# Late weights loaded in parts behind the second chunk's stack; statistics in two steps; centred tokens on GpSimd; a new order

**Profiler page.** The page is one execution under the profiler, slowest core; times in us unless marked ns, Lnnn a source line. Parts: engine busy times, 40 slices in busy tenths (PEclk is TensorE's granted clock), DMA queues, the critical chain, the costliest instruction groups (busy, mean ns, idle before and its releaser), DMA issues.

```text
span 575.7 us, 11945 instructions; the slowest of 8 cores (569.4 to 575.7 us)
## 1 busy us (share of the span) xinstructions
PE 489.0 (85%) x4808; PEld 238.0 (41%) x4808; DVE 406.1 (71%) x748; ACT 370.4 (64%) x513; POOL 140.2 (24%) x381
## 2 busy tenths in 40 slices
PE   3667989999898999988787888989899987998965
PEld 2544357346433733552122222342234444564544
DVE  4227895976878687687679879886895738578114
ACT  2415468688677676468565676659778793756832
POOL 6235331351233033203010100040311253312110
PEclk9557899999999999699989989998899998899979
DMA  8964710022050003303200000000700033000000
GB/s 148 247 137 113 126 18 2 1 65 50 2 112 3 1 3 66 82 2 83 29 1 2 3 2 0 3 3 2 159 10 2 19 69 71 15 2 13 3 1 9
DMA packets 37232, 24.21 MB, mean 42 GB/s; under 512 B 5832, under 2 KB 35768, under 8 KB 37048
## 3 DMA queue, kind: packets, MB, share of 16 engines
q1 hardware_dynamic: 37176, 23.44, 19.7%
HBM read 14.10 MB, written 8.91 MB: 40 GB/s over the span
## 4 chain that ended last, share of the span: by engine, by line
PE 54%; DVE 21%; ACT 12%; issue 5%; POOL 3%; DMA 3%; SPq 1%; POOLq 0%; DVEq 0%; ACTq 0%
PE PS L914 16%; DVE NM L1168 15%; PE PS L893 9%; ACT EXPS L1045 8%; PE PS L1015 8%; PE PS L865 8%; PE PS L840 4%; PE PS L1024 3%; DMA scratch_parts<-PARTS 2%; PE PS L937 1%; DVE WS L1385 1%; PE PS L957 1%; PE PS L881 1%; DMA KS<-scratch_parts 1%; DVE WD L1381 1%
## 5 line engine op out<-in xcount | busy, mean ns | idle before, releaser
L1168 DVE TENSOR_REDUCE NM<-PS 128x2 f32<-128x1024 f32 (+1 forms) x248 | 293.2, 1215 | 60.5 <-PE PS L872 31.2
L1045 ACT ACTIVATE EXPS<-PS 128x1024 f32<-128x1024 f32 (+1 forms) x280 | 247.6, 933 | 90.6 <-PE PS L893 88.4
L914 PE MATMUL PS<-EXPS,V 128*32 128x256 f32 (+2 forms) x1984 | 161.3, 403 | 3.0 <-ACT EXPS L1045 2.0
L893 PE MATMUL PS<-QS,KS 64*128 64x256 bf16 (+2 forms) x992 | 104.0, 283 | 28.4 <-DVE NM L1168 16.1
L865 PE MATMUL PS<-KS,QS 64*128 64x512 bf16 (+1 forms) x544 | 100.9, 389 | 18.5 <-ACT EXPS L1045 5.9
L893 PEld LDWEIGHTS PS<-QS,KS 64*128 64x128 bf16 x992 | 32.5, 95 | 118.1 <-issue 38.4
L1455 POOL CAST CT<-NM 128x8 bf16<-128x8 f32 (+2 forms) x44 | 8.8, 200 | 249.4 <-DVE NM L1182 131.9
L914 PEld LDWEIGHTS PS<-EXPS,V 128*32 128x32 f32 x1984 | 41.7, 110 | 51.9 <-issue 35.5
L865 PEld LDWEIGHTS PS<-KS,QS 64*128 64x128 bf16 x544 | 26.2, 97 | 73.1 <-issue 24.4
L1015 PE MATMUL PS<-HID,W 128*128 128x256 f32 x228 | 55.5, 400 | 0.8 <-ACT HID L1133 0.7
L1015 PEld LDWEIGHTS PS<-HID,W 128*128 128x128 f32 x228 | 44.7, 201 | 8.9 <-ACT HID L1133 2.3
(11 more groups left out here) (121 smaller groups left out, 454.5 us busy)
## 6 DMA issues: line engine op xcount, KB each, us to landing
KS<-scratch_parts SPq DMA_DIRECT2D x16, 192.0 KB, 4.6
scratch_parts<-PARTS SPq DMA_DIRECT2D x15, 192.0 KB, 2.5
QS<-scratch_parts SPq DMA_DIRECT2D x14, 192.0 KB, 4.4
scratch_parts<-PARTS SPq DMA_DIRECT2D x18, 128.0 KB, 2.0
W<-weights SPq DMA_DIRECT2D x1, 2050.0 KB, 16.8
QS<-query_rows SPq DMA_DIRECT2D x6, 256.0 KB, 9.6
KS<-scratch_parts SPq DMA_DIRECT2D x4, 384.0 KB, 6.1
scratch_parts<-PARTS SPq DMA_DIRECT2D x3, 384.0 KB, 2.8
```

Of the source, the lines that this page charges most:

```text
L893: last = pe.matmul(ring_bank(s, BANK, e)[:, i * n * P:(i + 1) * n * P], KS[at, par, 2 * g + q, kt * P:(kt + 1) * P], QS[at, par, 2 * g + q ...
L914: last = pe.matmul(to[32 * j:32 * j + 32, (lo - a0) * P:na * P], V[:, l % 2, kt, VW * h:VW * h + 32], exps(l, u, g, kt)[:, j, :], start=(k ...
L1045: act.activation(planes, both_banks(of, many * w).rearrange("p e (q n) -> p e q n", q=many), ACT.Exp)\
L1168: dve.tensor_reduce(least, both_banks(of, many * n).rearrange("p e (q n) -> p e q n", q=many), AXX, ALU.max, negate=True).then_inc(sm["v_r ...
```

**Old kernel.**

| | before |
|---|---|
| time, median of 3 runs | 577.75 us (575.19 to 611.86) |
| profiled execution: its own time, span of the slowest core | 577.47 us, 575.7 us |
| busy in the span: TensorE, VectorE, ScalarE, GpSimd | 85%, 71%, 64%, 24% |
| DMA moved | 24.21 MB, mean 42 GB/s |
| chain that ended last, by engine | TensorE 54%, VectorE 21%, ScalarE 12%, DMA 3% |

**Reference program.**

```python
x = x + 0.5 * ffn(layernorm(x))          # ffn: rms, causal attention with 16 heads of 8 and normed q and k,
x = x + attn(layernorm(x))               #      then rms and 4 experts (top 2 of 4), hidden 256
x = x + 0.5 * ffn(layernorm(x))          # attn: 16 heads of 8, ALiBi, no mask

def ffn(x):
    h = rms(x, n1_w)
    q, k, v = rms(heads(h @ wq.T), qn_w), rms(heads(h @ wk.T), kn_w), heads(h @ wv.T)
    ao = causal_softmax(q @ k.T * 8 ** -0.5) @ v @ wo.T
    x = x + ao (first 32 columns of ao are 0)
    xf = rms(x, n2_w)
    wts = top2(softmax(xf @ gate_w.T))
    o0 = gelu(xf @ e0_up.T) @ e0_down.T
    o1 = silu(xf @ e1_w1.T) * (xf @ e1_w2.T) @ e1_down.T
    o2 = gelu(gelu(gelu(xf @ e2_l1.T) @ e2_l2.T) @ e2_l3.T) @ e2_l4.T
    o3 = gelu(gelu(xf @ e3_down.T) @ e3_up.T) @ e3_out.T
    return x + sum(wts[e] * o[e]) (first 32 columns of the sum are 0)
```

**Change tried.** The late weights are four loads instead of one (`w_up`, `w_mid`, `w_down`, `w_attn`), each with its own semaphore, on which only the steps that read it wait; in the plan they and the four key and query rows of the second stack (`keys1.`, `rows1.`) depend on one another in a row, the first on the stack of the second chunk. The wait for the load before is in the plan alone: the SyncE text has none. In the statistics, GpSimd makes the factor RR of the norm first and signals it; RSTD is a step of its own (`p_rstd`), in the FFN layers only. Centring (`m_u`) moves from VectorE to GpSimd. ScalarE's first instruction is now a Sqrt on a dummy element. The planner gets other durations, one shared track for transfers, other `URGENCY` values for all 39 kinds and one more, and `RELUCTANCE` and `CUT_RELUCTANCE` of 0; where the cost is 0 its code neither adds `TABLE_US` nor notes the table.

```diff
+WEIGHTS = {"w_early": ("wq", "gate"), "w_up": ("gate", "wo"), "w_mid": ("wo", "d0"), "w_down": ("d0", "aq"), "w_attn": ("aq", None)}
+LATE = ["w_up", "w_mid", "w_down"] + [f"{k}1{e}" for k in ("keys", "rows") for e in range(2)] + ["w_attn"]
 LOADS = ["x0", "vectors", "w_early", "heads"] + [f"x{c}" for c in range(1, len(PREP[0]))] + \
-        [f"{k}{par}{e}" for par in range(2) for k in ("keys", "rows") for e in range(2)] + ["w_late"]
-
-URGENCY = {'m_up': 58.5,
...
-           'm_down': 22.2,
...
-           'score': 0.1,
...
+        [f"{k}0{e}" for k in ("keys", "rows") for e in range(2)] + LATE
+
+
+def weight_columns(name):
+    first, end = WEIGHTS[name]
+    return slice(WAT[first], WAT[end] if end else WCOLS)
+
+
+def weight_load(part):
+
+    return next(n for n in WEIGHTS if weight_columns(n).start <= WAT[part] < weight_columns(n).stop)
+
+
+URGENCY = {'p_rstd': 62.4,
+           'm_up': 7.7,
...
+           'm_down': 199.4,
...
+           'score': 1.7,
...
-RELUCTANCE = 3.0
+RELUCTANCE = 0
...
-CUT_RELUCTANCE = 1.0
-DMA_US = 2.2
-LANDING = {("load", "x0"): 3.5, ("load", "x1"): 4.0, ("load", "x2"): 6.0, ("load", "w_early"): 5.0, ("load", "heads"): 3.0,
-           ("load", "keys00"): 7.0, ("load", "keys01"): 7.0, ("load", "rows00"): 7.0, ("load", "rows01"): 7.0,
-           ("load", "keys10"): 9.0, ("load", "keys11"): 9.0, ("load", "rows10"): 9.0, ("load", "rows11"): 9.0,
-           ("load", "w_late"): 17.0, ("p_store",): 2.2, ("stack",): 4.6, ("rows2",): 5.0}
+CUT_RELUCTANCE = 0
+
+TRANSFER = {("load", "x0"): 0.8, ("load", "x1"): 0.8, ("load", "x2"): 1.5, ("load", "vectors"): 0.1, ("load", "heads"): 0.1,
+            ("load", "w_early"): 1.4, ("load", "w_up"): 2.5, ("load", "w_mid"): 2.8, ("load", "w_down"): 2.2, ("load", "w_attn"): 1.3,
+            ("load",): 1.7, ("p_store",): 0.8, ("stack",): 2.6, ("turn",): 0.3, ("rows2",): 3.4, ("m_x",): 0.5}
+LANDING_US = 1.7
 ISSUE_US = 0.62
-SIGNAL = {"t": 0.24, "s": 0.08, "v": 0.08, "g": 0.1}
+SIGNAL = {"t": 0.22, "s": 0.17, "v": 0.14, "g": 0.1}
...
     for name in LOADS:
-        step(("load", name), ("d", ISSUE_US, []))
+        after = []
+        if name in LATE:
+            at = LATE.index(name)
+            after = [("d", ("load", LATE[at - 1]) if at else ("stack", 0, 1, 1))]
+        step(("load", name), ("d", ISSUE_US, after))
     step(("draw",), ("g", 2.5, []))
     step(("ones",), ("v", 0.8, []))
     step(("w_early",), ("v", 0.4, [("d", ("load", n)) for n in ("vectors", "w_early")]))
-    step(("w_late",), ("v", 0.75, [("d", ("load", n)) for n in ("vectors", "w_late")]))
-    late = ("v", ("w_late",))
+    step(("w_up",), ("v", 0.82, [("d", ("load", n)) for n in ("vectors", "w_up")]))
+
+    def weighed(part):
+
+        load = weight_load(part)
+        return ("v", (load,)) if load in ("w_early", "w_up") else ("d", ("load", load))
...
-        weighed = ("v", ("w_early",)) if ffn else late
-        step(("p_stats", l, c), ("v", 0.1 + 0.3 * n, over), ("g", 1.9 + 0.15 * n, [("g", ("draw",))]))
-        step(("p_norm", l, c), ("v", 0.255 * n, [("g", ("p_stats", l, c)), old and ("t", ("p_turn",) + old)]))
+        weights_in = weighed("wq" if ffn else "aq")
+        step(("p_stats", l, c), ("v", 0.1 + 0.3 * n, over), ("g", 0.63 + 0.16 * n, [("g", ("draw",))]))
+        if ffn:
+            step(("p_rstd", l, c), ("g", 0.63 + 0.16 * n, [("g", ("p_stats", l, c))]))
+        step(("p_norm", l, c), ("v", 0.06 + 0.25 * n, [("g", ("p_stats", l, c)), old and ("t", ("p_turn",) + old)]))
...
-        stats = [("g", ("p_stats", l, k)) for k in chunks_over(l, (position(l, lo), position(l, n)))]
-        step(("m_u", l, c), ("v", 0.255 * n, [old and ("v", ("m_x",) + old)] + stats))
-        step(("m_ao", l, c), ("t", 0.75 * f, [("s", ("m_aturn", l, c)), late]), ("v", 0.1 + 0.5 * f, [("v", ("m_u", l, c))]))
+        stats = [("g", ("p_rstd", l, k)) for k in chunks_over(l, (position(l, lo), position(l, n)))]
+        step(("m_u", l, c), ("g", 0.05 + 0.4 * n, [old and ("v", ("m_x",) + old)] + stats))
+        step(("m_ao", l, c), ("t", 0.75 * f, [("s", ("m_aturn", l, c)), weighed("wo")]), ("v", 0.1 + 0.5 * f, [("g", ("m_u", l, c))]))
...
+    def transfer(name):
+        return TRANSFER.get(name[:2], TRANSFER.get(name[:1]))
+
     def length(op):
         if op[0] == "d":
-            return ops[op][0] + LANDING.get(op[1][:2], LANDING.get(op[1][:1], DMA_US))
+            return ops[op][0] + transfer(op[1]) + LANDING_US
...
-    running, start, now, table, cut = [], {}, 0.0, "exp", "whole"
+    running, start, now, table, cut, moving = [], {}, 0.0, "sqrt", "whole", 0.0
...
-            running += [(now + more + length(op), op), (free_at[e], None)]
+            ends = now + more + length(op)
+            if e == "d":
+                moving = max(moving, free_at[e]) + transfer(op[1])
+                ends = moving + LANDING_US
+            running += [(ends, op), (free_at[e], None)]
...
+                def wait_weights(part):
+
+                    load = weight_load(part)
+                    if load in ("w_early", "w_up"):
+                        pe_waits.wait_ge({"w_early": "v_early", "w_up": "v_late"}[load], sm, 1)
+                    else:
+                        pe_waits.wait_ge("d_" + load, sm, 16)
...
-                        pe_waits.wait_ge("v_early" if is_ffn(l) else "v_late", sm, 1)
+                        wait_weights(("aq", "ak")[w] if not is_ffn(l) else "wq")
...
+                act_waits.wait_ge("v_ones", sm, 1)
+                act.activation(ROOT[:, 0:1], CMP[:, 0, 0, 0:1], ACT.Sqrt)
...
-                    elif s[0] == "m_u":
-                        _, l, c = s
-                        lo, n = DONE[l][c]
-                        old = former(EXPERT_CHUNKS, (l, c))
-                        if old:
-                            dve_waits.wait_ge("v_x", sm, nth["v", ("m_x",) + old])
-                        dve_waits.wait_ge("g_stats", sm, latest("g", [("p_stats", l, k) for k in
-                                                                chunks_over(l, (position(l, lo), position(l, n)))]))
-                        for t in range(n):
-                            at = position(l, lo + t)
-                            last = dve.tensor_scalar(UM[:, t, :], tile(at), MV[:, at, 0:1], RSTD[:, at:at + 1],
-                                                     ALU.subtract, ALU.mult)
-                        last.then_inc(sm["v_work"], 1)
                     elif s[0] == "m_ao":
                         _, l, c = s
                         n = DONE[l][c][1]
-                        dve_waits.wait_ge("v_work", sm, nth["v", ("m_u", l, c)])
+                        dve_waits.wait_ge("g_u", sm, nth["g", ("m_u", l, c)])
...
                         if is_ffn(l):
-                            pool.tensor_scalar(RR[:, at], MV[:, at, 1], 1.0 + RMS_EPS, RMS_EPS * LN_EPS, ALU.mult, ALU.add)
+                            link(pool.tensor_scalar(RR[:, at], MV[:, at, 1], 1.0 + RMS_EPS, RMS_EPS * LN_EPS, ALU.mult, ALU.add))
                         else:
-                            pool.tensor_scalar(RR[:, at], MV[:, at, 1], LN_EPS, None, ALU.add)
+                            link(pool.tensor_scalar(RR[:, at], MV[:, at, 1], LN_EPS, None, ALU.add))
+                        pool.tensor_tensor(RR[:, at], RR[:, at], minus_half(n), ALU.pow).then_inc(sm["g_stats"], 1)
+                    elif s[0] == "p_rstd":
+
+                        _, l, c = s
+                        lo, n = PREP[l][c]
+                        at = slice(lo, lo + n)
+                        pool_waits.wait_ge("v_stats", sm, nth["v", ("p_stats", l, c)])
                         link(pool.tensor_scalar(RSTD[:, at], MV[:, at, 1], LN_EPS, None, ALU.add))
-                        pool.tensor_tensor(RR[:, at], RR[:, at], minus_half(n), ALU.pow)
-                        pool.tensor_tensor(RSTD[:, at], RSTD[:, at], minus_half(n), ALU.pow).then_inc(sm["g_stats"], 1)
+                        pool.tensor_tensor(RSTD[:, at], RSTD[:, at], minus_half(n), ALU.pow).then_inc(sm["g_rstd"], 1)
+                    elif s[0] == "m_u":
+                        _, l, c = s
+                        lo, n = DONE[l][c]
+                        old = former(EXPERT_CHUNKS, (l, c))
+                        if old:
+                            pool_waits.wait_ge("v_x", sm, nth["v", ("m_x",) + old])
+                        pool_waits.wait_ge("g_rstd", sm, latest("g", [("p_rstd", l, k) for k in
+                                                                chunks_over(l, (position(l, lo), position(l, n)))]))
+                        for t in range(n):
+                            at = position(l, lo + t)
+                            last = pool.tensor_scalar(UM[:, t, :], tile(at), MV[:, at, 0:1], RSTD[:, at:at + 1],
+                                                      ALU.subtract, ALU.mult)
+                        last.then_inc(sm["g_u"], 1)
...
```

(79 more changed lines are left out.)

**Effect.** The kernel now needs 7.5% more time.

The changed kernel takes 618.96 us (617.13 to 623.97) against 577.3 us of the kernel before beside it: ratio 1.0749, 95% interval 1.0664 to 1.0834. It is 7.5% slower. The ratios are of fast executions alone; one of the four of the kernel before was a slow one of 611.86 us.

What follows compares the result with a forecast made beforehand. Bounds: the first chunk's chain to first scores in the first 60 us, then the four engines' order of work after 80 us. Gains of 9 us plus 2 for the new order: 577.75 less 11 is 567 us, range 550 to 584.

Steps and rivals of the forecast that it cites:

- For the new order a gain of 2 us.: Order of work on the four engines, which sets the pace after 80 us: 2 us gained, a guess no row prices.
- The rival: ScalarE, RELUCTANCE 0: gelus among exponentials add 30 loads, 38 us, six tenths delaying TensorE (23 us); 590 us; slower by over 2%: 0.17.
- the 9 us of gain at the start: Sum of four terms: late loads 6, Sqrt table 1.3, two-step statistics 0.7, centrings 1 us.
- The chance of 0.17 for slower: Whole kernel: slower by over 2% had 0.17, within 2% 0.38, faster by over 2% 0.45.
- The late loads out of the first store's way: 6 us: First 60 us: first store loses up to 7.3 us, stack 1.1; 6 of these 8.4 counted, as other loads remain.
- The Sqrt table loaded ahead: 1.3 us: First chunk's chain in the first 60 us: the sqrt table load of 1.28 us is done ahead, 1.3 us gained.
- The statistics in two steps: 0.7 us: Way to the first normalised tile: one pow of 0.70 us is taken out, 0.7 us gained.
- Twelve centrings off VectorE: 1 us: Twelve centrings of 0.34 us leave VectorE, 4.1 us in all; 1 counted, GpSimd 24% busy, VectorE 21% of the chain.

**Why the prediction was wrong.**

The main cause of the measured outcome is the new order of the work, not the new parts: with all new parts and the old order the kernel takes 573.69 us, with the new order 618.96 us, so the order costs 45 us. Against a forecast of 567 us and a range up to 584 us the kernel took 618.96 us; the kernel before took 577.3.

- **"For the new order a gain of 2 us."** This is the step that failed, a guess that no row priced: measured, a loss of 45 us. It has two halves. The first are table loads that the plan no longer has: with the table functions replaced and all orders kept, the changed kernel gains 26.0 us and the kernel before 4.6, a difference of 21 us. 24 loads of 1.28 us stand on the chain that ended last, where 5 did. The second, some 20 us, stays with no loads left (592.95 against 573.01 us, the 3 us that the new parts give already taken off). It is there when the second unit of layer 1 begins: without loads its first exponential starts at 320.70 us in the changed kernel and at 302.11 in the kernel before. That unit needs the keys and queries of the last chunk of tokens, which is finished in layer 0 14 us later (267.2 against 253.3 us), and whose stack then lands 34.6 us after the start of its statistics where it took 17.5 before (with the loads in), as seven maxima, eight exponentials and others stand between the steps of this preparation. With the preparation moved forward by hand the kernel took 621.78 us, but the maxima placed with it held up the exponentials and the second unit began only 1.3 us sooner. So it is known where the 20 us have come about; that a better order there gives them back is not shown. Nor is this place the only one where an order can go wrong: the kernel before with only three signal times of its planner changed, by at most 0.09 us each, is 34 us slower without a change in the work. The old order may have been a fitted one; four re-drawn ones were 21 to 42 us slower. Which of the new values (the 40 of URGENCY, the durations, the cost of a cut) makes the second half was not tried.
- **The rival: gelus mixed into the exponentials, 30 more loads, 38 us, 590 us.** The mechanism was right for half of the loss, and the count wrong: 7 more loads, 9 us more on ScalarE. The cost comes from where they stand. With RELUCTANCE 0 alone the kernel before has 4 loads fewer and takes 611.32 us; without any load that order takes 598.11 us. Its sum has a slip as well: 577.75 and 23 less the 9 us of gain at the start is 592 us, and 590 takes off the order's 2 us too. The chance of 0.17 for slower was far too low, since the diff replaced every value of URGENCY, from which the orders come.
- **The late loads out of the first store's way: 6 us.** The store and the stack did get faster: with all new parts and the old order the first stack was issued at 21.79 us, 8 us sooner. The first exponential started only 5 us sooner (49.4 against 54.4 us), as TensorE's projections of the other chunks stand ahead of the first scores at half clock and hold them. The sum also took it that a gain at the start arrives at the end: the first chunk was finished 5.6 us sooner, the last one 0.5. All new parts together gave some 3 us (573.69 us, ratio 0.9955), not the 9 us that the sum had.
- **The Sqrt table loaded ahead: 1.3 us.** It came as forecast at its place: the load at 14.3 us left the chain, and from the landing of the second part of x to the first splitting it took 9.9 us (7.13 to 17.00) with all new parts and the old order, where it took 11.1 before (6.53 to 17.60). What of it reaches the end can't be told.
- **The statistics in two steps: 0.7 us.** There was nothing to gain with the old order, and the row was misread: GpSimd had finished both pows by 6.3 us in the kernel before, but on VectorE the second chunk's statistics stand ahead of the first norm, and they waited for x until 6.53 us. The first norm started at 7.24 us, 0.17 us after these statistics, and with all new parts and the old order at 7.84 us, 0.16 us after them. The new order puts the norm first, and there it starts at 5.82 us. Only later did the split help: at 151 us the chain of the kernel with all new parts and the old order has one pow where that of the kernel before had two.
- **Twelve centrings off VectorE: 1 us.** They take 0.80 us each on GpSimd instead of 0.34 on VectorE, and VectorE is busy 403.0 us instead of 406.1 with the old order. But on GpSimd they stand in others' way: the chain that ended last has none of them in the kernel before, and 5.8 us of them with all new parts and the old order (of these 1.7 us at 10.09 us, ahead of the squares of the first chunk, and 1.2 us at 525 us). So a loss is likelier than the gain; it wasn't measured by itself.

On table loads the Trainium skill, page "ScalarE: Activation LUTs", section "What ACT_TABLE_LOAD costs", gives about 1283 ns for the load and about 1380 ns more for a drain. By the first figure the trace agrees to the nanosecond (mean 1283). By the second it doesn't: in the changed kernel a load that starts at 140.12 us is followed by its exponential at 141.42, and that one, of 1.02 us, by the next load at 142.46. The measurement decides, so a switch costs 1.28 us here. The same page, section "Table sets: the hidden batching unit", advises to batch activations by set. By the count of loads the runs here don't order themselves: the kernel before loses 4.6 us by its 36 loads, the changed one 26.0 us by its 43, and the kernel before with RELUCTANCE 0, which has the fewest with 32, loses 13.2 us by them (611.32 less 598.11).

**What to carry to other kernels.**

A kernel whose instruction order comes from a planner with fitted weights has two parts, the work and the order, and a diff that touches the planner's numbers replaces the order everywhere: price the new parts by what the trace shows of them, but give the re-drawn order a wide range to the slow side, here 20 to 45 us of 577. To tell them apart, run the new parts with the old order, and take a suspected cost out with the order kept. Read the planner's own end time for every new order: it had 28 of the 34 us that three signal times cost, though for the changed kernel it had a gain. Take care with a cost of 0 in a planner where the code uses "cost above 0" to keep track of the state; the runs here put the tracking and the cost back together, so they don't show which of the two helps. Before a hole in a trace is called harmless, look whether the repair by hand won time at that very place: here it didn't.

**What the runs showed of the hardware.**

- ScalarE's table load is 1283 ns in the mean at every line that has one, and in the stretch from 138 to 148 us of the changed kernel the engine is idle some 0.02 us next to it; its cost for the kernel was 0.1 us per load (4.6 us for 35 of them) in the order before, 0.4 us (13.2 us for 31) in that with RELUCTANCE 0, and 0.6 us (26.0 us for 42) in the changed kernel.
- TensorE's granted clock fell after a hole: in the changed kernel TensorE did 2.95 us of work in the 10 us from 310, and the clock was 0.50, the 1.2 GHz level, in the 20 us that followed. Over the whole kernel the same matmuls were busy 508.2 us at a mean clock of 0.890 and 489.0 us at 0.929.
- A centring of 128 x 128 by `tensor_scalar` with two column operands takes 0.80 us on GpSimd and 0.34 us on VectorE.
- A transfer of 3 KB, issued right behind the four loads of a stack of 384 KB each: the chain of the changed kernel has it at 60.92 us for 9.87 us. There was no loss at that point: the exponential that waited for it started at 71.27 us, and the same one in the kernel before at 72.19 us.
